# Attention scores from two fp32r parts with two heads in the row halves of the array, maxima over two banks at once, and queries normalised on GpSimd

**Profiler page.** The page is one execution under the profiler, slowest core; times in us unless marked ns, Lnnn a source line. Parts: engine busy times, 40 slices in busy tenths (PEclk is TensorE's granted clock), DMA queues, the critical chain, the costliest instruction groups (busy, mean ns, idle before and its releaser), DMA issues.

```text
span 1827.6 us, 39032 instructions
## 1 busy us (share of the span) xinstructions
PE 1708.8 (94%) x8920; PEld 995.3 (54%) x8921; DVE 1180.8 (65%) x2340; ACT 1008.7 (55%) x1938; POOL 437.4 (24%) x814
## 2 busy tenths in 40 slices
PE   3999999999999999999966999999998999999997
PEld 0333333333333333333325888888887888888885
DVE  7999998999999999998822434343443434344342
ACT  1687887878877877787762333333332333333332
POOL 2244444444444444444230000000000000000000
PEclk9899999999999999999997999999999999999999
DMA  7668677686786786776756211111115412122121
GB/s 122 114 139 163 147 148 146 142 155 151 143 166 138 148 166 137 150 161 141 195 173 249 103 46 46 35 46 37 44 46 213 177 60 69 52 63 69 52 69 35
DMA packets 179556, 212.81 MB, mean 116 GB/s; under 512 B 17408, under 2 KB 132096, under 8 KB 177984
## 3 DMA queue, kind: packets, MB, share of 16 engines
q1 hardware_dynamic: 174240, 195.23, 45.9%
q0 software_dynamic: 5280, 17.11, 2.8%
HBM read 102.11 MB, written 59.57 MB: 88 GB/s over the span
## 4 chain that ended last, share of the span: by engine, by line
PE 69%; DMA 12%; SPq 9%; issue 4%; DVE 2%; ACT 2%; POOL 1%; POOLq 0%; DVEq 0%; ACTq 0%
PE v_bank L864 21%; PE o_bank L913 20%; DMA qst<-qparts 8%; PE v_bank L743 7%; PE o_bank L771 7%; PE a_bank L757 7%; SPq L330 4%; PE a_bank L732 4%; SPq L343 3%; PE v_bank L732 3%; DMA sorted_rows<-row,slot 2%; DMA x_res<-in_x 1%; ACT probs L605 1%; DVE max_head L962 1%; SPq L336 0%
## 5 line engine op out<-in xcount | busy, mean ns | idle before, releaser
L605 ACT ACTIVATE probs<-a_bank 128x512 f32<-128x512 f32 x1024 | 533.4, 604 | 139.8 <-PE a_bank L757 138.9
L743 PE MATMUL v_bank<-kst,qst 96*128 (+1 forms) x1024 | 400.0, 394 | 63.9 <-DMA qst<-qparts 38.1
L913 PE MATMUL o_bank<-down_sb,act_t 128*128 x1584 | 412.0, 402 | 2.1 <-issue 2.1
L864 PE MATMUL v_bank<-up_sb,f_lnt 128*128 x1584 | 402.0, 403 | 4.1 <-issue 2.2
L757 PE MATMUL a_bank<-qst,kst 98*128 (+1 forms) x1024 | 391.8, 386 | 4.0 <-ACT probs L605 3.7
L864 PEld LDWEIGHTS v_bank<-up_sb,f_lnt 128*128 128x128 f32 x1584 | 294.0, 190 | 74.9 <-issue 9.3
L962 DVE TENSOR_REDUCE maxes<-v_bank 128x1 f32<-128x512 f32 x512 | 325.0, 676 | 2.5 <-PE v_bank L743 2.3
L962 DVE TENSOR_REDUCE max_head<-v_bank 128x1 f32<-128x512 f32 x512 | 318.7, 677 | 8.1 <-PE v_bank L743 7.7
L913 PEld LDWEIGHTS o_bank<-down_sb,act_t 128*128 128x128 f32 x1584 | 288.0, 188 | 63.0 <-issue 3.0
L771 PE MATMUL o_bank<-probs,vt 128*32 128x512 f32 x2048 | 275.5, 610 | 0.0
L1093 DVE TENSOR_TENSOR leaky<-v_bank,half_h 128x512 f32<-128x512 f32 x132 | 91.4, 692 | 253.7 <-ACT half_h L706 253.7
(11 more groups left out here) (99 smaller groups left out, 1368.4 us busy)
## 6 DMA issues: line engine op xcount, KB each, us to landing
kst<-kparts SPq DMA_DIRECT2D x192, 128.0 KB
qst<-qparts SPq DMA_DIRECT2D x192, 128.0 KB, 6.7
rows_in<-sorted_rows SPq DMA_DIRECT2D x66, 258.0 KB, 2.7
down_sb<-down_t SPq DMA_DIRECT2D x8, 2048.0 KB, 13.6
partial<-y_out SPq DMA_DIRECT2D x33, 256.0 KB, 2.9
part_in<-partial SPq DMA_DIRECT2D x33, 256.0 KB, 3.3
c_in<-in_ctx SPq DMA_DIRECT2D x32, 256.0 KB, 5.3
x_in<-in_x SPq DMA_DIRECT2D x32, 256.0 KB
```

The lines of the kernel that those rows point to most:

```text
L605: nc.scalar.activation(probs[:, q % 4, hh, :], a_slot(it, s, hh)[0][:, :], ACT.Exp, scale=SCALE).then_inc(a_read, 1)
L743: nc.tensor.matmul(bank[:, :], qst[0:KR, b % RING, h, j * P:(j + 1) * P], kst[0:KR, b % RING, h, :], start=True, stop=True).then_inc(v_fil ...
L864: last = nc.tensor.matmul(h_bank[hs % 2][:, :], f_lnt[:, a, k, :], up_sb[:, expert, w, k, hs * 512:(hs + 1) * 512], start=(k == 0 and (a, ...
L913: last = nc.tensor.matmul(y_bank[:, :], act_t[:, a, k, :], down_sb[:, place, w, k, :], start=(k == 0 and (a, w) == PRODUCTS[0]), stop=(k = ...
```

**Starting point.**

| What | Value |
|---|---|
| Time, median of 3 | 1821.85 us |
| Span of the profiled execution | 1827.6 us |
| TensorE matmul busy | 1708.8 us (94%) |
| VectorE busy | 1180.8 us (65%) |
| ScalarE busy | 1008.7 us (55%) |
| GpSimd busy | 437.4 us (24%) |
| Chain that ended last | TensorE 69%, DMA 12%, SyncE's queue 9% |
| TensorE's wait at L743 for the stacked queries (DMA) | 38.1 us in all |
| Weight load of a shifted score (bf16, 98 rows), mean | 97 ns from 400 to 800 us |
| Weight load of an expert product (fp32r, 128 rows), mean | 190 ns |
| Copy of maxima, `maxes` from `max_head` (L986), mean | 873 ns from 400 to 800 us |
| Rounding of a rest on ScalarE (L642, L649), mean | 644 and 652 ns from 400 to 800 us |
| Rest of a cut on GpSimd (L541, L550, L563, L566), mean | 1151 to 1156 ns from 400 to 800 us |

**Task.**

```python
# x, ctx: (32, 128, 512)
def attention(q, k, v):                  # 8 heads, each (16, 512)
    qh = q.reshape(32 * 8, 16, 512)      # kh, vh likewise
    qk = einsum('bdm,bdn->bmn', qh, kh) / sqrt(16)
    return einsum('bmn,bcn->bcm', softmax(qk, axis=-1), vh).reshape(32, 128, 512)

def experts(x, w_router, w_fc, w_proj):  # 2 experts, 512 -> 2048 -> 512
    probs = softmax(x @ w_router.T); e = argmax(probs)
    h = x @ w_fc[e].T
    a = where(h >= 0, h, 0.5 * h) ** 2
    return (a @ w_proj[e].T) * probs[e]

x = x + attention(layernorm(x), ctx, ctx)
x = x + experts(layernorm(x), w_router, w_fc, w_proj)
```

**Patch.** Queries, keys and the maxima are cut into two fp32r parts instead of three bf16 ones, and three combinations of 16 rows are stacked instead of six: 48 rows of contraction, 50 with the maxima. The heads 0 to 3 take the rows 0 to 63 of the array, the heads 4 to 7 the rows 64 to 127, and the matmuls of a pair of heads follow each other. The four score banks become two pairs, and one VectorE instruction takes the maxima of both banks of a pair; the maxima have a ring of three and are not copied. The normalised queries are made on GpSimd instead of VectorE. The loop advances three batches at a time, so that slots of the rings are constants. The pad rows of the stacked keys are set to one before the first input is loaded.

```diff
@@ -39,13 +39,15 @@
     HI, LO = 0, 1
     ROW = M + 4
     LEAD = 4
-    SPLIT = 6
+    SPLIT = 3
     KR = SPLIT * DH
+    HALF = P // 2
+    STACKS = 2 * SPLIT
     EPS = 1e-5
     SCALE = 1.0 / float(DH) ** 0.5
     RING = 3
-    K_PART = [0, 1, 0, 1, 2, 0]
-    Q_PART = [0, 0, 1, 1, 0, 2]
+    K_PART = [0, 1, 0]
+    Q_PART = [0, 0, 1]
     assert D == P and M == 512 and NQ == H and NB == NE * HID // P
...
 
-        v_bank = [psum(f"v_bank{n}", [P, 512]) for n in range(4)]
+        v_bank = [psum(f"v_bank{n}", [P, 2, 512]) for n in range(2)]
...
-        kst = sb("kst", [P, RING, H, M], BF16)
-        qst = sb("qst", [P, RING, H, M], BF16)
+        kst = sb("kst", [P, RING, GH, M], F32R)
+        qst = sb("qst", [P, RING, GH, M], F32R)
...
-        kparts = sb("kparts", [P, 3, M], BF16)
-        qparts = sb("qparts", [P, 3, M], BF16)
-        krest = sb("krest", [P, M], F32)
-        qrest = sb("qrest", [P, M], F32)
+        kparts = sb("kparts", [P, 2, M], F32R)
+        qparts = sb("qparts", [P, 2, M], F32R)
         qf = sb("qf", [P, M], F32)
...
-        max_head = sb("max_head", [P, LEAD * NCH], F32)
-        maxes = sb("maxes", [P, H * NCH], F32)
-        cparts = sb("cparts", [H * NCH, 2, P], BF16)
-        crest = sb("crest", [H * NCH, P], F32)
+        vt = sb("vt", [P, NG, 2 * NCH, 2, 2 * DH], F32)
+        vt_next = sb("vt_next", [P, RING, M], F32)
+        maxes = sb("maxes", [P, RING, 2, GH * NCH], F32)
+        cparts = sb("cparts", [H * NCH, 2, P], F32R)
...
         MORE = NCH
-        V_ORDER = [(s, j) for s in range(NQ) for j in range(NCH + (s in (0, 2, 4, 6)))]
+        V_ORDER = [(s, j) for s in range(NQ) for j in (0, 1, MORE)[:2 + (s in (0, 2, 4, 6))]]
+        A_HEADS = (0, 2, 1, 3)
         A_ORDER = [(s, j) for s in range(NQ) for j in range(GH + (s in (1, 3, 5, 6)))]
...
             def load_inputs(b):
 
-                wait(sp, krest_done, b)
-                wait(sp, k1_done, b)
+                wait(sp, k_lo_done, b)
+                wait(sp, k_hi_done, b)
                 if not isinstance(b, int) or b > 0:
                     sp.wait_ge(a_read, a_through(b - 4, 5, MORE))
-                sp.dma_start(c_in[:, :], ctx_dh[b]).then_inc(c_loaded, 16)
+                for a in range(2):
+                    sp.dma_start(c_in[a * HALF:(a + 1) * HALF, :], ctx_ad[b, a]).then_inc(c_loaded, 16)
                 wait(sp, q_done, b)
-                sp.dma_start(x_in[:, :], x_dh[b]).then_inc(x_loaded, 16)
-
+                for a in range(2):
+                    sp.dma_start(x_in[a * HALF:(a + 1) * HALF, :], x_ad[b, a]).then_inc(x_loaded, 16)
+
+            sp.wait_ge(v_const, 3)
             load_inputs(0)
             for kind, block_of in ((0, wfc_block), (1, wpr_block)):
                 sp.dma_start(wst[kind][:, :], block_of(0)).then_inc(wst_loaded[kind], 16)
...
                     for n, part in enumerate(K_PART):
-                        if part == 0:
-                            wait(sp, k1_done, b + 1)
-                        if part == 1:
-                            wait(sp, k2_done, b + 1)
-                        sp.dma_start(kst[n * DH:(n + 1) * DH, b % RING, :, :],
-                                     kparts[:, part, :]).then_inc(k_stacked, 16)
+                        for a in range(2):
+                            sp.dma_start(kst[a * HALF + n * DH:a * HALF + (n + 1) * DH, slot, :, :].bitcast(F32),
+                                         kparts[a * HALF:(a + 1) * HALF, part, :].bitcast(F32)).then_inc(k_stacked, 16)
...
-                    for n, made in ((0, c1_done), (1, c2_done)):
-                        sp.wait_ge(made, b + 1)
-                        sp.dma_start(qst[KR + n:KR + n + 1, b % RING, :, :],
-                                     cparts[:, n, :]).then_inc(c_stacked, 16)
+                    b, slot = it + 1, (r + 1) % RING
+                    for n in (HI, LO):
+                        if n == HI:
+                            sp.wait_ge(c_hi_done, b + 1)
+                        else:
+                            sp.wait_ge(v_read, v_through(it, 4, MORE))
+                        for a in range(2):
+                            row = a * HALF + KR + n
+                            sp.dma_start(qst[row:row + 1, slot, :, :].bitcast(F32),
+                                         cparts[a * GH * NCH:(a + 1) * GH * NCH, n, :].bitcast(F32)).then_inc(c_stacked, 16)
...
-            def step(it):
+            def step(it, r):
                 b = it + 3
                 if has(it):
-                    values(it, it, 1)
+                    values(it, it, 1, r)
                 if has(b):
 
-                    pool.wait_ge(k1_done, b + 1)
-                    wait(pool, k2_done, b)
-                    pool.tensor_tensor(krest[:, :], c_in[:, :], kparts[:, 0, :], ALU.subtract).then_inc(krest_done, 1)
+                    pool.wait_ge(k_hi_done, b + 1)
+                    pool.tensor_tensor(kparts[:, LO, :], c_in[:, :], kparts[:, HI, :].bitcast(F32),
+                                       ALU.subtract).then_inc(k_lo_done, 1)
                     power(rstd1[:, :], mv1[:, 1:2], ve1, mv1_done, ve1_done, rstd1_done, b)
                 if has(it - 1):
                     power(row[:, M + 1:M + 2], row[:, M + 1:M + 2], ve2, mv2_done, ve2_done, rstd2_done, it - 1)
+                if has(b):
+
+                    pool.wait_ge(rstd1_done, b + 1)
+                    wait(pool, q_lo_done, b)
+                    settled(pool)
+                    pool.tensor_scalar(qf[:, :], x_in[:, :], mv1[:, 0:1], rstd1[:, 0:1], ALU.subtract,
+                                       ALU.mult).then_inc(q_done, 1)
                 if has(it):
                     split_weights(it, 0)
-                if has(b):
-                    pool.wait_ge(k2_done, b + 1)
-                    pool.wait_ge(krest_done, b + 1)
-                    pool.tensor_tensor(kparts[:, 2, :], krest[:, :], kparts[:, 1, :], ALU.subtract).then_inc(k3_done, 1)
                 if has(it + 1):
-
-                    pool.wait_ge(v_read, v_through(it, 4, MORE))
-                    wait(pool, c_stacked, 32 * (it + 1))
-                    settled(pool)
-                    pool.tensor_copy(cparts[:, 1, :], crest[:, :]).then_inc(c2_done, 1)
-                    values(it, it + 1, 0)
+                    values(it, it + 1, 0, (r + 1) % RING)
                 if has(it):
                     split_weights(it, 1)
                 if has(b):
-                    pool.wait_ge(q1_done, b + 1)
-                    wait(pool, q2_done, b)
-                    pool.tensor_tensor(qrest[:, :], qf[:, :], qparts[:, 0, :], ALU.subtract).then_inc(qrest_done, 1)
-                    pool.wait_ge(q2_done, b + 1)
-                    pool.wait_ge(qrest_done, b + 1)
-                    pool.tensor_tensor(qparts[:, 2, :], qrest[:, :], qparts[:, 1, :], ALU.subtract).then_inc(q3_done, 1)
+                    pool.wait_ge(q_hi_done, b + 1)
+                    pool.tensor_tensor(qparts[:, LO, :], qf[:, :], qparts[:, HI, :].bitcast(F32),
+                                       ALU.subtract).then_inc(q_lo_done, 1)
                 if has(it - 1):
...
-                    if s == 4 and has(b):
-                        sc.wait_ge(krest_done, b + 1)
-                        nc.scalar.activation(kparts[:, 1, :], krest[:, :], ACT.Copy).then_inc(k2_done, 1)
                     if s == 6 and has(b):
                         sc.wait_ge(q_done, b + 1)
-                        wait(sc, q_stacked, 16 * SPLIT * b)
-                        nc.scalar.activation(qparts[:, 0, :], qf[:, :], ACT.Copy).then_inc(q1_done, 1)
-                    if s == 7 and has(b):
-                        sc.wait_ge(qrest_done, b + 1)
-                        nc.scalar.activation(qparts[:, 1, :], qrest[:, :], ACT.Copy).then_inc(q2_done, 1)
+                        wait(sc, q_stacked, 16 * STACKS * b)
+                        nc.scalar.activation(qparts[:, HI, :], qf[:, :], ACT.Copy).then_inc(q_hi_done, 1)
...
-            def score(it, s, j):
-
-                b, h = score_head(it, s)
-                if h == 0 and j == 0:
-                    pe.wait_ge(k_stacked, 16 * SPLIT * (b + 1))
-                    pe.wait_ge(q_stacked, 16 * SPLIT * (b + 1))
+            def score(it, r, s, j):
+
+                b, u = score_unit(it, s, j)
+                slot, hp, c = score_slot(r, s), u // NCH, u % NCH
+                if u == 0:
+                    pe.wait_ge(k_stacked, 16 * STACKS * (b + 1))
+                    pe.wait_ge(q_stacked, 16 * STACKS * (b + 1))
                 bank, before = v_slot(it, s, j)
                 wait(pe, v_read, before)
-                nc.tensor.matmul(bank[:, :], qst[0:KR, b % RING, h, j * P:(j + 1) * P],
-                                 kst[0:KR, b % RING, h, :], start=True, stop=True).then_inc(v_filled, 1)
-
-            def shift(it, s, hh):
+                for a in range(2):
```

(127 more changed lines are left out.)

146 lines of the change are left out of this document (53 added, 93 removed).

**After the run.** Run time went up by 2.6%.

The changed kernel is slower: 1872.97 us against 1823.32 us (medians of 4 runs each), a ratio of 1.0261 with the interval 1.0234 to 1.0288. The profiled executions have spans of 1863.5 and 1827.6 us, so they show 36 of the 50 us: the profiled execution is the fastest of the changed kernel's four (1865.3 to 1878.2 us), while that of the kernel before is a little slower than its four timed ones (1819.8 to 1826.9 us).

The account below looks back on a forecast made before the run. The prediction took TensorE to bound the attention stage, with VectorE close behind. From 1822 us it subtracted 125 for the faster batches and added 12 at the start, with the experts' half unchanged: 1709 us, range 1645 to 1790 us.

Parts of the forecast that it names:

- The stage is bound by TensorE: Attention stage: TensorE sets the pace, with VectorE close behind; 27.9 us a batch falls to 24, 125 us less over 32 batches.
- A pair in the row halves: Scores on TensorE: the two heads' matmuls overlap at an estimated 0.30 us a pair, 9.6 us a batch instead of 14.1.
- The products, transposes and waits: TensorE's work besides scores in the attention stage: 13.8 us a batch, taken to stay unchanged.
- the smaller ring: Score buffers: with only two, some waits return, so 24 us a batch was taken where TensorE needs 23.4.
- VectorE falls from 26.2 to 20.8 us a batch: VectorE in the attention stage: joined maxima save 2.8 us, queries 1.7, the copy of maxima 0.9; about 20.8 us left.
- the saving of 2.8 us: VectorE's maxima: 16 instructions of about 1.18 us instead of 32 shorter ones save 2.8 us a batch.
- The start: Before the first input load: two memsets of 6,144 elements, about 6 us each, add 12 us.
- The rival: Attention stage: row halves don't overlap and the two-buffer ring stalls TensorE; 28.2 us a batch, about 1843 us; chance of slower 0.09.

**Why the prediction was wrong.**

The prediction said 1709 us, from a pace of 24 us a batch instead of 27.9, and a start 12 us later. The pace of the attention stage did not move: batches without a stretch of lower TensorE clock (a dip) take 28.0 us after and 27.8 us before. The main cause is that what TensorE saved became waiting. In these batches it was busy 24.8 us instead of 26.5, and idle 3.2 us instead of 1.3; 25.0 us in 400 us, 1.8 us a batch, are a new wait for the exponential that frees one of three shifted-score banks. That explains why nothing was won. The loss comes on top of it: of the 36 us between the profiled executions 15.9 are a later start, about 8 more dips in the middle of the stage, 9 slower last batches, and 5 the slightly slower pace.

- **The stage is bound by TensorE, so what TensorE saves is saved.** This step failed, twice over. First, the kernel before was bound by TensorE only in part: over 400 us, 37% of its chain of waits was the landing of stacked queries and SyncE's issuing of keys and queries, and with the query DMAs left out it took 37 us less. The prediction had read the chain of 28 us, in which none of this stands. Second, TensorE was the busiest engine, 95%, but a step of a batch has two engines in series around three banks of shifted scores. In the chain of waits a step of the kernel before took 2.85 us (eight scores of 0.22 us, the first 0.1 us longer after the products, and 0.99 us of products). After the change it took 2.91 us: a pair of shifted scores 0.48, the first exponential 0.60 with 0.11 us around it, the fourth shifted score 0.49, a pair of scores 0.24, products 0.99. TensorE arrived earlier at the fourth shifted score and waited there for the exponential that frees its bank; from 400 to 800 us it waited 25.0 us so, where the kernel before had no such wait. ScalarE, in turn, idled 83.5 us for TensorE, after 60.5. Two runs bear this out: with every key and query DMA left out from the fourth batch on, the changed kernel still took 27.6 us a batch (1830.3 us), and with the exponentials cut to a quarter as well the pace without dips fell to 26.3 us. The whole kernel gained only 8 us by it (1822.2 us), as 8 of 26 middle batches then had a dip. With only the query DMAs left out, the short exponentials bought nothing (1839.2 against 1839.6 us): SyncE's queue took over, with the reload of x at 13.7% of the chain of waits and the issuing of keys at 10.8%. A fourth bank for shifted scores was not tried, so the price of the handover is known from the short exponentials alone: 1.3 to 1.4 us a batch. With the query DMAs alone left out, the kernel before took 26.6 us a batch (1783.7 us) and the changed one 27.6 (1839.6 us): where the queries don't bind, the changed kernel is the slower one by 1.0 us a batch.
- **A pair in the row halves costs 0.30 us, so the scores take 9.6 us a batch instead of 14.1.** This term was mis-sized, though not by the pair. The overlap is real: a pair of scores adds 0.24 us to the chain, where two scores had added 0.44. The Trainium skill, "TensorE: Matmul & The Clock Gate", Part 3, lets tiles in different row groups start about 4 ns apart. The trace nearly agrees: a pair adds 0.24 us where a single score had added 0.22. But four shifted scores and two pairs of scores took 1.53 us a step even with no stacks and short exponentials (0.43 + 0.24 + 0.62 + 0.24), against 1.86 us before, so 2.6 us a batch and not 4.5 were to be had on TensorE. The first pair after the products costs 0.43 us, and the fourth shifted score is alone, because its bank isn't free when the third one's is.
- **The products, transposes and waits, 13.8 us, stay.** They did not: TensorE's idle time in batches without a dip rose from 1.3 to 3.2 us. The prediction carried them over as a constant and added 0.6 us for the smaller ring.
- **VectorE falls from 26.2 to 20.8 us a batch.** It fell to 23.5. A maximum over two banks takes 1.22 us (1.18 was said), but the saving of 2.8 us was worked out from single durations, and neighbouring maxima overlap: before, 457 maxima of 676 ns kept VectorE busy for 287.3 us, 0.63 us each. Per batch that is 20.1 us, after the change 19.3, so 0.8 us were saved. It didn't matter for the time, since VectorE was hardly on the chain (3.2% of it). ScalarE came out as foreseen, 21.4 us (21.3 was said). With the maxima cut to a quarter the kernel without query DMAs came from 27.7 to 27.3 us a batch; that bounds what the maxima in the ring of two pairs cost, as long as the exponentials hold the pace.
- **The start.** Right in size: two memsets of 5.18 us, each with 1.3 us ahead of it, hold the first load until 14.5 us, and the first score comes 11.5 us later than before. The first batch is finished 15.9 us later. With the loads freed of that wait the first score came at 26.8 us and the kernel took 1860.8 us, 12 us less in the median, though its executions overlap with those of the change.
- **What was left out: the queue and the clock.** The query stack was in the table of the kernel before, with 38.1 us of wait (19.3 of them one wait at the start), and the prediction had no term for it. Leaving it out takes 37 us off the kernel before and 33 us off the changed one. The change made SyncE issue two DMAs instead of one for each input and four instead of two for the maxima, while the stacks stayed twelve DMAs of 0.6 us. TensorE's wait for the queries rose from 9.2 to 15.1 us in 400 us, its longest from 1.3 to 2.3 us. A wait for VectorE of 9.5 us went at the same time, so that in all TensorE waited 18.4 us before the scores, after 19.4: the waiting there did not grow, but single waits became longer. In the one stretch looked at closely the clock fell right after a wait of 2.04 us. 8 of 26 middle batches had a dip instead of 4, and such a batch took 1.8 us longer. Without the query DMAs 1 of 26 was left. Dips came without any wait for queries as well: with the exponentials cut to a quarter too, 18 of 26 had one.
- **The rival.** The prediction named non-overlapping halves and the two-buffer ring as the way to a slower kernel, at 1843 us. Its pace of 28.2 us came close to the measured 28.0, but by luck, as neither was the cause: the halves overlap, and the ring is worth 0.4 us a batch.

Open remain two things. With the product moved between the third and the fourth shifted score the wait for the exponential was gone (1.0 us instead of 26.5), yet batches without dips took 28.4 us: TensorE was busy 1.4 us a batch more, and waited 13.6 us in 400 us for VectorE's maxima instead of 2.8. So removing that wait in this way won nothing, and whether another order of work would win wasn't tested. And the same kernel spent 9 of 26 batches at a mean clock of 0.54 to 0.73 and took 1978.9 us; why the clock stayed low longer there wasn't found.

**What to carry to other kernels.**

An engine at 95% in a pipeline with rings of two or three buffers isn't a limit by itself: write the chain of one step through all engines that share the ring, with the new durations, and look at which instruction will now arrive before its buffer is free. In-order issue makes that arrival a wait for everything behind it. Read the chain of waits over many batches, and not over one of them: here 28 us showed TensorE alone, and 400 us showed SyncE's queue as well. Where several loops hold nearly the same pace (here 26.3 to 28 us a batch, as one after the other was taken away), a saving on one pays at most the distance to the next, so take each loop away in turn before believing a sum. And an idle stretch of TensorE can cost more than itself, since its clock can fall behind it: here such a batch took 1.8 us longer. Last, a saving worked out from durations of single instructions overstates what the engine gains where they overlap.

**What the runs showed of the hardware.**

- The time that SyncE needs to issue a DMA did not follow its rows: between 400 and 520 us six stack DMAs of 128 KB each took 3.93 to 4.26 us with 128 rows of 1 KB before and 3.75 to 4.40 us with 64 rows of 2 KB after. Halving the rows saved next to nothing on the queue.
- A weight load of 50 rows in fp32r took 188 ns, one of 98 rows in bf16 97 ns; in the chains of a step shown above neither appears.
- The normalised queries, 128x512 with two scalars per row, took 2.61 us on GpSimd between 400 and 800 us, 2.10 us at the start, and 1.73 us on VectorE before.
- TensorE's granted clock fell after an idle stretch of 2.04 us in the middle of the attention stage, and one product took 1.93 us instead of 1.07.
- With the product moved between two shifted scores, TensorE's clock stayed at 0.50 from 595 to 616 us while TensorE was busy 20.7 of 21 us. Just before, it had been busy 0.34 of 3 us. A busy engine alone did not bring the full clock back there.
- Maxima of one bank each (676 ns) overlapped, and kept VectorE busy 0.63 us each; two banks in one instruction took 1.22 us. Joining them saved 0.8 us of VectorE's time on the 32 maxima of a batch.
